# Second attention of a two-layer kernel: diagonal score blocks of four heads in one PSUM bank

**Profiler page.** One profiled execution on the slowest core, in us unless ns is written; L12 is line 12 of the kernel. 1 busy time (PEld: TensorE's weight loads), 2 busy tenths in 40 slices (PEclk: granted clock), 3 DMA queues, 4 the chain that ended last, 5 costly groups with the idle time before them and its releaser, 6 DMA issues. The chain is left out here.

```text
span 3288.7 us, 53958 instructions
## 1 busy us (share of the span) xinstructions
PE 2870.1 (87%) x17348; PEld 1696.3 (52%) x17349; DVE 2156.6 (66%) x4620; ACT 1672.2 (51%) x3836; POOL 1766.0 (54%) x2330
## 2 busy tenths in 40 slices
PE   5677899899899989989988998988879999999990
PEld 3454545545555555554555554444346666666660
DVE  5767887897888888888788888757432222222226
ACT  2344566667657657666765765765512222222224
POOL 6886656766765775775676585241232222222225
PEclk8778999999999999999999999999889999999995
DMA  1000000000000000000000000001333333333325
GB/s 47 4 14 9 10 9 16 16 21 19 21 27 11 28 20 16 26 19 21 19 21 26 13 26 17 14 24 59 129 93 58 51 58 59 58 53 58 58 44 207
DMA packets 101517, 123.20 MB, mean 37 GB/s; under 512 B 14256, under 2 KB 90032, under 8 KB 100272
## 3 DMA queue, kind: packets, MB, share of 16 engines
q1 hardware_dynamic: 74992, 85.01, 8.5%
q0 software_dynamic: 25728, 34.88, 6.2%
q10 hardware_dynamic: 576, 0.53, 0.0%
HBM read 58.23 MB, written 61.36 MB: 36 GB/s over the span
## 5 line engine op out<-in xcount | busy, mean ns | idle before, releaser
L909 ACT ACTIVATE wd<-SP_ 128x512 f32<-128x512 f32 (+3 forms) x1536 | 723.2, 488 | 478.8 <-PE SP_ L1595 338.1
L1211 DVE TENSOR_REDUCE NM<-MX 128x1 f32<-128x512 f32 (+3 forms) x1216 | 763.2, 655 | 245.0 <-PE MX L1552 146.6
L1549 PE MATMUL MX<-KST,QST 96*128 96x512 bf16 (+3 forms) x1536 | 454.3, 333 | 102.6 <-DVE NM L1211 89.6
L572 POOL TENSOR_TENSOR wg<-wu 128x1024 f32<-128x1024 f32 x256 | 487.7, 1926 | 85.9 <-DVE wu L1047 85.7
L1781 POOL DMA_INDIRECT scratch_h<-Y,XG x136 | 212.3, 1561 | 594.6 <-DVE Y L1844 501.3
L1592 PE MATMUL SP_<-QST,KST 99*128 99x512 bf16 (+3 forms) x1536 | 500.9, 333 | 34.9 <-ACT wd L909 14.7
L1822 DVE TENSOR_TENSOR AG<-UB,SL 128x512 f32<-128x512 f32 x136 | 94.1, 692 | 464.8 <-PE UB L1861 464.8
L1799 ACT ACTIVATE SL<-GB 128x512 f32<-128x512 f32 x136 | 81.3, 598 | 603.0 <-PE GB L1861 603.0
L1060 DVE TENSOR_TENSOR wg<-wu,SUM 128x1024 f32<-128x1024 f32 x256 | 309.7, 1212 | 83.1 <-PE SUM L1446 83.1
L1549 PEld LDWEIGHTS MX<-KST,QST 96*128 96x128 bf16 x1536 | 135.0, 97 | 432.8 <-DVE NM L1211 299.0
L1609 PE MATMUL OA<-wd,V 128*32 128x512 f32 (+3 forms) x3072 | 335.0, 509 | 1.1 <-ACT wd L909 0.4
(11 more groups left out here) (246 smaller groups left out, 4999.7 us busy)
## 6 DMA issues: line engine op xcount, KB each, us to landing
XG<-scratch_xs SPq DMA_DIRECT2D x136, 130.0 KB, 2.1
wu<-in_L_attn_x SPq DMA_DIRECT2D x64, 128.0 KB, 2.1
scratch_x<-wu SPq DMA_DIRECT2D x64, 128.0 KB, 1.7
scratch_h<-H SPq DMA_DIRECT2D x64, 128.0 KB, 1.7
X<-scratch_x SPq DMA_DIRECT2D x16, 512.0 KB, 4.0
out<-X SPq DMA_DIRECT2D x16, 512.0 KB, 2.9
wg<-in_L_ffn_Wg SPq DMA_DIRECT2D x8, 512.0 KB
wu<-in_L_ffn_Wu SPq DMA_DIRECT2D x8, 512.0 KB
```

The source lines that it names most:

```text
L572: sg["prod1"].by(pool.tensor_tensor(P1[:, k // 2, (k % 2) * hh * D:(k % 2 + 1) * hh * D].rearrange("p (h e d) -> p h e d", h=hh, e=HD), QK ...
L909: sg["exp"].by(act.activation(PR[:, n % 8, q0:512], SP_[:, n % 2, q0:512], ACT.Exp))
L1211: sg["mx"].by(dve.tensor_reduce(NM[:, u % 2, part, i, h:h + heads], MX[:, index % 2, 0:heads * n].rearrange("p (h n) -> p h n", n=n), AX.X ...
L1549: m = pe.matmul(out[:, k], QST[0:MROW, j % 2, g * G + h + k, i * P:(i + 1) * P], KST[0:MROW, keys % RK, g, 0:n], start=k == 0, stop=not la ...
```

**Old kernel.**

| | before |
|---|---|
| median time | 3288.45 us (3288.26 to 3292.18, 3 runs) |
| profiled execution, time and span | 3290.54 us, 3288.7 us |
| PE, DVE, ACT, POOL busy over the span | 87%, 66%, 51%, 54% |
| 800 to 1300 us: PE, DVE, ACT busy of 500 us | 453.67, 429.58, 321.82 |
| 1300 to 1800 us: PE, DVE, ACT busy of 500 us | 450.30, 428.52, 323.91 |
| granted clock there | 0.98 and 0.99 |

**Reference program.**

```python
q = (h @ Wq).reshape(b, s, H, HD)
k = (h @ Wk).reshape(b, s, HKV, HD)
v = (h @ Wv).reshape(b, s, HKV, HD)
q = _apply_rope(q, cos, sin)
k = _apply_rope(k, cos, sin)
k = jnp.repeat(k, rep, axis=2)
v = jnp.repeat(v, rep, axis=2)
scores = jnp.einsum('bqhd,bkhd->bhqk', q, k) / np.sqrt(HD).astype(np.float32)
causal = jnp.tril(jnp.ones((s, s), dtype=bool))
scores = jnp.where(causal[None, None], scores, jnp.finfo(scores.dtype).min)
attn = jax.nn.softmax(scores, axis=-1)
ctx = jnp.einsum('bhqk,bkhd->bqhd', attn, v).reshape(b, s, H * HD)
```

**Change tried.** A step on the diagonal is cut into pieces. The 128 x 128 diagonal blocks of all four heads are one product of 512 columns, one product with the mask repeated four times, and one exponential, at the first tick of the step. What lies right of the diagonal follows as pieces of as many heads as 512 columns hold: four pieces of 384 columns (one at each tick, the first behind the diagonal piece), two of 2 x 256 (at the second and third tick), one of 4 x 128 (at the second tick), none in the last step. The steps below the diagonal stay as they are. The semaphore counts follow the pieces.

```diff
--- before.py
+++ after.py
@@ -251,6 +251,22 @@
             for u in range(NU):
                 for kt in range(length(u)):
                     yield u, kt
+
+        def pieces(u, kt):
+
+            r = kt - CH * unit(u)[2]
+            if r < 0:
+                return [(h, h, h + 1, 0, 512, False) for h in range(G)]
+            q0, q1 = r * P, (r + 1) * P
+            cut = [(0, 0, G, q0, q1, True)]
+            if q1 < 512:
+                heads = min(G, 512 // (512 - q1))
+                cut += [((0 if r == 0 else 1) + i, h, h + heads, q1, 512, False) for i, h in enumerate(range(0, G, heads))]
+            return cut
+
+        PIECES_TO = [0]
+        for u, kt in steps():
+            PIECES_TO.append(PIECES_TO[-1] + len(pieces(u, kt)))
 
         def last_step(j):
 
@@ -856,7 +872,7 @@
                     j, k = t // CH, t % CH
                     if j >= RK:
                         old = j - RK
-                        need("s", G * last_step(old if old % 2 else old + 1))
+                        need("s", PIECES_TO[last_step(old if old % 2 else old + 1)])
                     sg["kts"].by(act.activation(KST[0:MROW, j % RK, :, k * P:(k + 1) * P],
                                                 GB[0:MROW, :].bitcast(BF16)[:, 0:HKV * P].rearrange("p (h s) -> p h s", h=HKV), ACT.Copy))
 
@@ -864,7 +880,7 @@
                     need("tpq", 2 * t + i + 1)
                     j, k = t // CH, t % CH
                     if j >= 2:
-                        need("s", G * last_step(j - 2))
+                        need("s", PIECES_TO[last_step(j - 2)])
                     sg["qts"].by(act.activation(QST[0:MROW, j % 2, 8 * i:8 * (i + 1), k * P:(k + 1) * P],
                                                 (GA, GB)[i][0:MROW, :].bitcast(BF16).rearrange("p (h s) -> p h s", h=8), ACT.Copy))
 
@@ -900,14 +916,17 @@
                             need("nm", TURN_INDEX[u - 1] + 1)
                         sg["ot"].by(act.activation(OT[:, :], OA[:, :], ACT.Copy))
 
-                    for u, kt in steps():
-                        q0 = max(0, kt - CH * unit(u)[2]) * P
+                    for k, (u, kt) in enumerate(steps()):
+                        row = G * k % 8
                         for h in range(G):
-                            need("s", n + 1)
-                            if n >= 8:
-                                need("pv", (n - 8) // G + 1)
-                            sg["exp"].by(act.activation(PR[:, n % 8, q0:512], SP_[:, n % 2, q0:512], ACT.Exp))
-                            n += 1
+                            for tick, h0, h1, qa, qb, _ in pieces(u, kt):
+                                if tick == h:
+                                    need("s", n + 1)
+                                    if k >= 2:
+                                        need("pv", k - 1)
+                                    bank = SP_[:, n % 2, 0:(h1 - h0) * (qb - qa)].rearrange("p (h q) -> p h q", h=h1 - h0)
+                                    sg["exp"].by(act.activation(PR[:, row + h0:row + h1, qa:qb], bank, ACT.Exp))
+                                    n += 1
                             if kt == 0 and h == G - 1 and u >= 1:
                                 out(u - 1)
                             yield
@@ -1581,25 +1600,25 @@
                             elif kind == "turn":
                                 turn_out(*args)
 
-                    def scores(u, kt, h):
+                    def scores(u, kt, h0, h1, qa, qb, diag):
                         j, g, c = unit(u)
                         n = state["n"]
-                        q0 = max(0, kt - CH * c) * P
-                        diag = kt >= CH * c
                         if n >= 2:
                             need("exp", n - 1)
                         keys = j - c + kt // CH
-                        m = pe.matmul(SP_[:, n % 2, q0:512], KST[0:KROWS, keys % RK, g, (kt % CH) * P:(kt % CH + 1) * P],
-                                      QST[0:KROWS, j % 2, g * G + h, q0:512], start=True, stop=not diag)
+                        bank = SP_[:, n % 2, 0:(h1 - h0) * (qb - qa)].rearrange("p (h q) -> p h q", h=h1 - h0)
+                        m = pe.matmul(bank, KST[0:KROWS, keys % RK, g, (kt % CH) * P:(kt % CH + 1) * P],
+                                      QST[0:KROWS, j % 2, g * G + h0:g * G + h1, qa:qb], start=True, stop=not diag)
                         if diag:
-                            m = pe.matmul(SP_[:, n % 2, q0:q0 + P], identb[:, :], mask_kq[:, :], start=False, stop=True)
+                            m = pe.matmul(bank, identb[:, :], mask_kq[:, :].unsqueeze(1).broadcast_to([P, G, P]),
+                                          start=False, stop=True)
                         sg["s"].by(m)
                         state["n"] += 1
 
                     def weighted_values(k, u, kt):
                         j, g, c = unit(u)
                         q0 = max(0, kt - CH * c) * P
-                        need("exp", G * (k + 1))
+                        need("exp", PIECES_TO[k + 1])
                         keys = j - c + kt // CH
                         need("v2", CH * keys + kt % CH + 1)
                         if kt == 0 and u > 0:
@@ -1617,7 +1636,9 @@
                         if kt == 0:
                             need("mrow%d" % (u % 2), 48 * (u // 2 + 1))
                         for h in range(G):
-                            scores(u, kt, h)
+                            for tick, *piece in pieces(u, kt):
+                                if tick == h:
+                                    scores(u, kt, *piece)
                             if h == 1 and k >= 1:
                                 weighted_values(k - 1, *order[k - 1])
                             maxima(PLAN[G * k + h + 1])
```

**Estimate beforehand.** It took TensorE, VectorE and ScalarE in lockstep as the bound, with TensorE waiting mostly for VectorE's row maxima. Of 40 us fewer exponential waits, 40% would arrive, 16 us, giving 3273 us, range 3252 to 3291 us.

**After the run.** Run time stayed within half a per cent, down by 0.44%.

The changed kernel takes 3277.29 us (median, 3270.56 to 3283.65, 11 runs) against 3291.21 us (3288.21 to 3300.55, 11 runs). The ratio is 0.9956, with a 95% interval of 0.9949 to 0.9964: about 14 us or 0.4% faster.

A forecast was written before the change was run, and what follows sets the result against it.

The forecast's parts named there:

- ScalarE loses five fixed parts of 168 ns a unit, 54 us in all: Diagonal steps: 11 exponentials replace 16 over the same columns, so ScalarE saves 0.84 us a unit, 54 us in all.
- the waits for an exponential fall by 0.6 us a unit, 40 us in all, of which 40% arrive, 16 us: Diagonal steps, two score banks: 11 hand-overs for 16 halve TensorE's 1.26 us a unit of waits; 16 us arrive.
- TensorE's own work gives under 0.2 us a unit: Diagonal steps: 15 products replace 32 but columns stay, so TensorE's own work gains under 0.2 us a unit.
- TensorE's main wait is for VectorE and is left alone: Steady stage: TensorE's weight loads wait 190.6 us for VectorE's row maxima, which the change does not touch.
- The rival, wide pieces at the first ticks that delay the row maxima, 3314 us: Steps' first ticks: two 0.2 us delays a unit reach VectorE, about 3314 us; chance of over 0.2% slower 0.11.

**Why the time fell, and where the prediction was right and wrong.**

**The main cause.** The kernel is 0.44% (14 us) faster for two reasons of comparable size; ScalarE's saved work gives at most 2 us of it. First, TensorE issues 15 products instead of 32 per unit (one key/value head and one chunk of 512 queries, 64 in all). With the 17 put back in their old widths, and all else as changed, the ratio rose from 0.9956 to 0.9973, some 6 us; with ScalarE's 16 exponentials in both kernels the same 17 products cost 10 us (3278.78 against 3288.95 us). Second, the arrangement: with all 32 products and all 16 exponentials back, but in the merged banks and at the new ticks, 6 us of gain stayed (0.9982, interval 0.9973 to 0.9991). The last diagonal step's one piece now stands wholly at that step's first tick. Moved to the third or fourth tick, with nothing else changed and all the work still saved, it took away the whole gain and more: 3303.58 us (1.0031) and 3300.97 us (1.002), 21 to 25 us slower than the change as made. Moving only the second and third steps' pieces later cost nothing (0.9959). ScalarE's 16 exponentials put back alone cost nothing (0.9950); on top of the 32 products they cost 2.1 us.

**Why that place counts.** All engines run fixed orders. Between the first and third tick of the last step, TensorE and ScalarE have work for the next tile, among it a transposition that ScalarE copies out. In the trace of the changed kernel the step's scores start at 1194.23 us and their exponential at 1194.87 us, both ahead of the transposition at 1198.24 us, in time in which ScalarE would wait for TensorE. With the piece at the fourth tick ScalarE waits 8.46 us in one go, and the scores follow at 1221.12 us behind a transposition at 1215.67 us. Before the change one of the four heads' blocks stood ahead and three behind. That the cost is a step at this point, and not a cost per tick, is shown by the third tick costing as much as the fourth. The tile to be transposed is not what is waited for: VectorE had written it at 1188.87 us, 9 us ahead, and before 2370 us TensorE never waited for it in the changed kernel. Whether it is this instruction or a neighbour in the same slots that sets the step was not tested.

**How much of it is the clock.** The order alone does not account for the loss. With the piece at the fourth tick the granted clock was lower as well: 0.945 over its 11 runs (0.943 to 0.947) against 0.950 (0.948 to 0.953). In the place just named it was 0.54 over 7 us where the changed kernel had 1.00, and 16 products in a row took 3.62 us in place of 1.91 us. Two tiles there took 66.60 us at 0.91 against 61.97 us at 0.97, but the six tiles behind them, at full clock in both kernels, 209.97 us against 208.56 us. Three such pairs of tiles hold 11.1 of the 18.0 us lost up to 1748.14 us of the changed kernel. So the late place costs about 0.2 us a tile at full clock, and a large part of its price came where TensorE fell to its lower clock. Over its runs the kernel before took 3290.18 us at a mean clock of 0.953 and 3299.23 us at 0.947, 1.5 us for each 0.001; by that estimate the clock alone is some 8 of the 21 us. Why the clock falls lower with the late piece is not shown. The two kernels with 17 products put back had a mean clock of 0.948, so by the same estimate some 3 of those 6 to 10 us came by way of the clock. The gain over the kernel before is not a difference of clock: both stood at 0.950.

**Step: ScalarE loses five fixed parts of 168 ns a unit, 54 us in all.** The instructions' durations bear it out (1536 of mean 488 ns became 1216 of mean 573 ns, 53 us less in sum), but the engine's time does not: its busy time fell by 31.5 us (1672.2 to 1640.7), because activations that follow each other at once overlap. With the 320 exponentials put back it rose by 18.3 us, 57 ns for each. Two of 384 columns in a row took 0.83 us together, where one takes 486 ns. The Trainium skill, "ScalarE: Activation LUTs", section "What ACT_TABLE_LOAD costs", says that back-to-back activations overlap by about 93 ns; an estimate by that figure is that 168 ns of fixed part are worth about 75 ns in a full queue. The two in a row here overlap by 0.14 us, so the trace shows the overlap and somewhat more of it. And little or none of it reached the end: with 16 exponentials back the ratio was 0.9950, the same within its interval, and with 32 products beside them they cost 2.1 us.

**Step: the waits for an exponential fall by 0.6 us a unit, 40 us in all, of which 40% arrive, 16 us.** This is the term that failed. Between 800 and 2200 us, some 42 units, TensorE's weight loads waited 47.9 us after and 52.9 us before: 5 us less, where the step took 25 us. The most that it could give over 64 units is about 8 us, and at 40% some 3 us. The step halved the wait without having looked at which steps hold it. Put down to the product that follows each load, about 26 us of it lay in products of full width off the diagonal, and as much is there after the change, with the merged pieces of full width right of the diagonal; about 27 us lay in the diagonal steps, and 21 us are left there, now all ahead of the 384-column pieces of the first diagonal step. The 16 us, and with them the 3273 us, were right by luck: the measured 3277 us came from two terms that the sum left out, TensorE's products and the arrangement.

**Step: TensorE's own work gives under 0.2 us a unit.** The bound held, for the wrong use: 6 to 10 us over 64 units are 0.09 to 0.16 us a unit. The sum then counted it as nothing. It was the largest part of the gain that a run isolates, some 3 us of it, by the estimate above, by way of the clock. The columns stayed, as said: the merged mask starts 0.22 us after the scores, four narrow ones took 0.06 us each. The Trainium skill, "TensorE: Matmul & The Clock Gate", section "Back-to-back issue gap", gives 134 cycles for an isolated product of 128 columns and 518 for 512 at 2.4 GHz, an estimate of 0.056 and 0.216 us; the trace agrees with both. By that, merging saves 4 times 0.056 less 0.216, or 0.008 us for each four made one; 17 products fewer a unit would be, as an estimate, about 0.045 us, less than the 0.09 to 0.16 us a unit measured. How the rest divides among clock, issue, weight loads and signals, no run here separates.

**Step: TensorE's main wait is for VectorE and is left alone.** Right: 190.6 us before, 193.3 us after in the same stretch, and VectorE's busy time was 2156.6 us before and 2156.7 us after.

**The rival, wide pieces at the first ticks that delay the row maxima, 3314 us.** It did not happen in the change. A related cost appeared when single-head pieces were put at the early ticks without merging: 3359.58 us, 66 us slower. The waits there are at the two banks: the products' waits for exponentials went from 13.7 to 76.3 us, and those of the weight loads from 89.9 to 146.7 us. That points to merging as what makes the early place affordable; the run moved the pieces of three steps at once, so the 66 us are not those of the last step alone.

**What stays open.** The 6 us of arrangement hold the place of the last step and the five fewer hand-overs together; a merged piece has one place where the four heads had four, so no run keeps the old places with 11 hand-overs. The lead over the kernel before is also uneven over the run: it was 15.1 us at the 24th tile's store (1240.87 us before, 1225.76 us after) and 11.5 us at the 60th (2340.28 and 2328.81 us), with little change between the 24th and the 48th. One pair of profiles shows this. Part of it goes with the clock, which does not fall at the same tiles in the two kernels: from 1700 to 1750 us it was 0.97 before and 0.86 after.

**What to carry to other kernels.**

When engines run fixed orders in lockstep, work that is merged can be worth as much for where the merged piece stands as for the instructions saved: put it into time in which the next engine would wait anyway. Before counting a saved wait, look up in which steps that wait lies: here half of a 52.9 us wait was credited to the change, and 5 us of it went. After such a merge, move the merged piece by a tick or two in both directions and time it: here that was worth 21 to 25 us, more than the merge. Compare the granted clock of the two kernels before a wait is called the cause: here 11.1 of 18.0 us that the late place cost lay in stretches where it fell lower.

**Hardware behaviour not expected.**

One product and its mask a unit, moved from the first to the fourth tick of a step, took the mean granted clock from 0.948 to 0.953 (11 runs) down to 0.943 to 0.947 (11 runs), with the same number of products.

One exponential over four separate rows of 128 columns takes the time of one over 512 adjacent columns (mean 595 ns in the mixed group, 597 ns before), and a product whose moving operand is a 128-column mask repeated four times starts its successor after 0.22 us, as one of 512 real columns does. Two activations of 384 columns back to back took 0.83 us, not 0.97 us, so removing one from a full queue gives back less than its fixed part. The timeline of the kernel before, ACT, shows them as one entry of two (start us, us for both):

```profile
1636.01 0.83 ACT L909 ACTIVATE wd<-SP_ 128x384 f32<-128x384 f32 x2 [0.35 <-PE SP_ L1595]
```
